# Two expert layers and the attention between them issued as one pipeline of twenty steps

**Profile.** How to read it: one execution, slowest core, us unless ns; L and a number is a source line. 1 busy time by engine, 2 the same in 40 slices (tenths; PEclk the granted TensorE clock), 3 DMA queues, 4 the chain that set the end, 5 groups by cost and what they waited for, 6 DMA issues and landing times. The chain is left out here.

```text
span 1464.7 us, 29706 instructions
## 1 busy us (share of the span) xinstructions
PE 1121.9 (77%) x10496; PEld 727.1 (50%) x10496; DVE 940.8 (64%) x2961; ACT 807.4 (55%) x1818; POOL 654.9 (45%) x679
## 2 busy tenths in 40 slices
PE   3798899974656789998986676466679889988753
PEld 2566676653123266555654554243235556655553
DVE  6578768763746677777636775666677778775321
ACT  4665655544146568777673344222567677866432
POOL 5334445455421336554445565321225545644452
PEclk9699999985579699889998989676978999989876
DMA  8000000001212344434222020202224444432223
GB/s 266 2 2 2 2 2 2 2 1 56 94 49 68 109 139 148 144 106 154 79 90 81 19 71 21 75 12 88 88 68 140 129 127 143 152 113 90 62 92 101
DMA packets 116337, 116.69 MB, mean 80 GB/s; under 512 B 9288, under 2 KB 100040, under 8 KB 116040
## 3 DMA queue, kind: packets, MB, share of 16 engines
q1 hardware_dynamic: 101488, 74.84, 16.6%
q0 software_dynamic: 11008, 36.81, 7.7%
q10 hardware_dynamic: 3696, 3.15, 0.7%
HBM read 73.01 MB, written 42.15 MB: 79 GB/s over the span
## 5 line engine op out<-in xcount | busy, mean ns | idle before, releaser
L2275 DVE TENSOR_REDUCE NM<-bank 128x2 f32<-128x512 f32 x512 | 339.7, 686 | 176.9 <-PE bank L1717 172.9
L1236 ACT ACTIVATE PBS<-bank 128x512 f32<-128x512 f32 x512 | 294.1, 601 | 208.7 <-PE bank L1711 204.9
L1711 PE MATMUL bank<-QS,KS 50*128 50x256 bf16 x1024 | 199.2, 296 | 100.2 <-DVE NM L2275 38.8
L871 POOL TENSOR_TENSOR rs<-ve,half 128x4 f32<-128x4 f32 x88 | 91.3, 1038 | 385.9 <-DVE ve L2182 281.3
L1717 PE MATMUL bank<-KS,QS 48*128 48x256 bf16 x1024 | 210.0, 310 | 26.8 <-DVE NM L2275 17.2
L1711 PEld LDWEIGHTS bank<-QS,KS 50*128 50x128 bf16 x1024 | 68.1, 98 | 229.3 <-issue 115.3
L1689 PE MATMUL bank<-PBS,V 128*32 128x256 f32 x2048 | 158.4, 433 | 1.4 <-ACT PBS L1236 1.4
L980 POOL DMA_INDIRECT scr_x<-XS,POS x64 | 63.7, 996 | 81.8 <-DVE POS L2237 62.9
L1717 PEld LDWEIGHTS bank<-KS,QS 48*128 48x128 bf16 x1024 | 67.3, 100 | 56.8 <-DVE NM L2275 40.7
L1689 PEld LDWEIGHTS bank<-PBS,V 128*32 128x32 f32 x2048 | 57.8, 118 | 59.0 <-issue 31.5
L1211 ACT ACTIVATE HB<-bank,W 128x128 f32<-128x128 f32 x256 | 74.1, 389 | 19.2 <-PE bank L1650 18.9
(11 more groups left out here) (321 smaller groups left out, 2533.0 us busy)
## 6 DMA issues: line engine op xcount, KB each, us to landing
QS<-scr_q SPq DMA_DIRECT2D x64, 192.0 KB
KS<-scr_k SPq DMA_DIRECT2D x56, 192.0 KB
XD<-scr_x SPq DMA_DIRECT2D x16, 448.0 KB
scr_q<-PQ SPq DMA_DIRECT2D x32, 192.0 KB, 2.0
scr_k<-PQ SPq DMA_DIRECT2D x28, 192.0 KB, 2.1
scr_q<-PQ SPq DMA_DIRECT2D x32, 128.0 KB, 1.9
scr_y<-YB SPq DMA_DIRECT2D x16, 256.0 KB, 2.3
scr_k<-PQ SPq DMA_DIRECT2D x28, 128.0 KB, 1.9
```

What stands on the lines that cost most here:

```text
L871: pool.tensor_tensor(rs_[:, :], ve_[:, :], half[:, 0:ve_.shape[1]], ALU.pow).then_inc(rstd_sem, 1)
L1236: act.activation(PB[i % PB_SLOTS][:, :, :], bank[1 + i % 2][:, :].rearrange("p (k t) -> p k t", k=2), ACT.Exp).then_inc(A.e, 1)
L1711: last_s = pe.matmul(bank[1 + s % 2][:, k * T:(k + 1) * T], KS[1 - par][r, b, s // 2, k * P:(k + 1) * P], QS[1 - par][r, b, s // 2, :], st ...
L2275: dve.tensor_reduce(NM[:, 2 * b + qt, h:h + 3:2], bank[3 + i % 2][:, :].rearrange("p (u t) -> p u t", u=2), AX_X, ALU.max, negate=True).th ...
```

**Old kernel.**

| | us or share |
|---|---|
| median of three runs (lowest to highest) | 1472.92 (1471.34 to 1474.75) |
| span of the profiled execution | 1464.7 |
| PE busy | 1121.9 us, 77% |
| DVE busy | 940.8 us, 64% |
| ACT busy | 807.4 us, 55% |
| POOL busy | 654.9 us, 45% |
| mean granted PE clock, share of full | 0.862 |

**Computes.**

```python
x = x + 0.5 * _L0_ffn_ref(_layernorm(x), ...)
x = x + _L0_attn_ref(_layernorm(x), ...)          # gated linear attention
x = x + 0.5 * _L0_ffn_ref(_layernorm(x), ...)
x = x + 0.5 * _L1_ffn_ref(_layernorm(x), ...)     # expert layer
x = x + _L1_attn_ref(_layernorm(x), ...)          # attention over 256 tokens
x = x + 0.5 * _L1_ffn_ref(_layernorm(x), ...)     # the same expert layer again

def _L1_ffn_ref(src, ...):                        # 16 heads of width 8, 4 experts
    q, k, v = heads(src @ Wq + bq), heads(src @ Wk + bk), heads(src @ Wv + bv)
    attn = softmax(q @ k.T * HEAD_DIM ** -0.5) @ v @ Wo + bo
    x = _layer_norm(src + attn, ln1_g, ln1_b)
    expert_idx = remainder(floor(x @ router_w + router_b), 4)
    ff_out = relu(x @ W1[e] + b1[e]) @ W2[e] + b2[e]    # e = expert_idx of each token
    return _layer_norm(x + ff_out, ln2_g, ln2_b)

def _L1_attn_ref(x, ...):
    values, k, q = _proj_ln(x, Wv, ...), _proj_ln(x, Wk, ...), _proj_ln(x, Wq, ...)
    return softmax(k @ q.T) @ values + x
```

**Modification.** Both expert layers become one pipeline of UNITS = 16 units (pairs 0 to 7, and the same pairs again), with twenty steps instead of twice twelve. A unit of the second layer starts its preparation in step 7 of the whole and so on. The attention of pair p is cut into about 35 items, each with a slot of its own, shifted by one step (32 slots) a pair. Products other than the scores and weighted sums take banks 0, 6 and 7 in turn, and one waits at issue for the last reader of its bank (`room`, `held`). Several buffers go: ZN, ZG, YG, EN, EG, qkr, the second RAW and the KQV and YX copies; their work is done in place, and YV, RAW and kqT get buffers of their own. Loops over pairs at the end are written out. The arithmetic of a unit or a pair is the same.

```diff
-    61: ((1, "norm"), (0, "exp"), (2, "turn"), (2, "raw"), (0, "main"), (3, "pre")),
-    ...
+UNITS = 2 * PAIRS
+ATTN = {"a_stats": 155, "a_rstd": 154, "a_scale": 157, "a_yx": 155, "a_turn": 161, "a_yt": 161, "a_proj0": 164,
+      "a_proj1": 165, "a_proj2": 168, "a_proj3": 170, "a_raw0": 164, "a_raw1": 165, "a_raw2": 167, "a_raw3": 170,
+      "a_rawst": 171, "a_rawrs": 165, "a_norm": 176, "a_vg": 177, "a_kT0": 178, "a_kT1": 180, "a_kc0": 178,
+      "a_kc1": 180, "a_s0": 181, "a_s1": 186, "a_max0": 183, "a_max1": 186, "a_exp0": 184, "a_exp1": 190,
+      "a_pT0": 186, "a_pT1": 191, "a_pc0": 186, "a_pc1": 191, "a_av": 194, "a_fin": 194}
+BANKS = {"x_turn": 6, "q": 7, "k": 6, "v": 0, "m0T": 0, "m1T": 6, "sums0": 0, "sums1": 7, "anT": 6, "wo": 0,
+      "ranks": 0, "xd0": 6, "xd1": 7, "up0": 6, "up1": 6, "up2": 6, "up3": 6, "up4": 6, "up5": 6, "up6": 6,
+      "down0": 7, "down4": 7, "a_turn": 7, "a_proj0": 0, "a_proj1": 6, "a_proj2": 0, "a_proj3": 0, "a_kT0": 6,
+      "a_kT1": 6, "a_s0": 0, "a_s1": 0, "a_pT0": 6, "a_pT1": 6, "a_av": 0}
+def place_items():
+    ...
+    for name, slot in ATTN.items():
+        for p in range(PAIRS):
+            due.setdefault(name, {})[SLOTS_H * p + slot] = p
+            at_bank[name, p] = BANKS.get(name)
+    ...
+SLOTS_ALL = range(0, SLOTS_H * (UNITS + 4))
-            experts_steps(engine, experts, beside_experts, 0)
-            ...
-            experts_steps(engine, last, beside_last, 0)
+            for g in SLOTS_ALL:
+                layers(g)
```

On PE, one of the attention's pieces before and after:

```diff
-                    if piece == "main":
-                        pe.wait_ge(V.e, q * 4 + 4)
-                        for u in range(2):
-                            for t in range(TP):
-                                last = pe.transpose(bank[pair_bank(q) + u][:, t * P:(t + 1) * P], PA[:, t, u * P:(u + 1) * P],
-                                                    ident)
-                            last.then_inc(V.pT, 1)
-                        pe.wait_ge(V.pc, q * 2 + 2)
-                        ...
+                def room(b):
+
+                    if b in held:
+                        pe.wait_ge(*held[b])
+                    return bank[b]
+                ...
+                    for b in range(2):
+                        if (p := due(f"a_pT{b}", g)) is not None:
+                            at = AT_BANK[f"a_pT{b}", p]
+                            pe.wait_ge(V.e, 4 * p + 2 * b + 2)
+                            to = room(at)
+                            for t in range(2):
+                                for u in range(2):
+                                    last = pe.transpose(to[:, (2 * t + u) * P:(2 * t + u + 1) * P],
+                                                        PA[:, 2 * b + t, u * P:(u + 1) * P], ident)
+                            last.then_inc(V.pT, 1)
+                            held[at] = (V.pc, 2 * p + b + 1)
```

More of the change, by code:

```diff
@@ new lines @@
+BANKS = {"x_turn": 6, "q": 7, "k": 6, "v": 0, "m0T": 0, "m1T": 6, "sums0": 0, "sums1": 7, "anT": 6, "wo": 0,
[3 rows of a table added]
+FIRST_BANKS = {"x_turn": 0, "q": 0, "k": 0, "v": 0}
+LAST_BANKS = {"up1": 4, "up3": 4, "up5": 4}
+IN_ORDER = (("divide0", "divide1"), ("copy0", "copy1"), ("sums0", "sums1"), ("xd0", "xd1"), ("xt0", "xt1"),
[7 rows of a table added]
+def place_items():
+    due, at_bank = {}, {}
+    for back, names in BACK.items():
+        for name in names:
+            for c in range(UNITS):
+                n = c + back
+                slots = START if n < 0 else AT if n < UNITS else TAIL
+                due.setdefault(name, {})[SLOTS_H * n + slots[name]] = c
+                special = FIRST_BANKS if n < 0 else LAST_BANKS if n >= UNITS + 2 else {}
+                at_bank[name, c] = special.get(name, BANKS.get(name))
+    for name, slot in ATTN.items():
+        for p in range(PAIRS):
+            due.setdefault(name, {})[SLOTS_H * p + slot] = p
+            at_bank[name, p] = BANKS.get(name)
+    for name in due:
+        assert list(due[name].values()) == sorted(due[name].values()), name
+    when = {(name, c): g for name in due for g, c in due[name].items()}
+    for names in IN_ORDER:
+        turns = [when[name, c] for c in range(UNITS) for name in names if (name, c) in when]
+        assert turns == sorted(turns), names
+    for c in range(UNITS):
+        assert when["max0", c] < SLOTS_H * (c + 1) and when["max1", c] < SLOTS_H * (c + 1) + SLOTS_H // 2
+        for last, first in (("key1", "z"), ("key4", "key0"), ("place3", "key4"), ("x_moments", "x_stats"),
+                            ("z_moments", "z_stats"), ("acc_moments", "acc_stats"), ("place3", "place0")):
+            assert c + 1 == UNITS or when[last, c] < when[first, c + 1], (last, first)
+        for first, then in (("x_stats", "x_moments"), ("z", "z_stats"), ("z_stats", "z_moments"), ("acc", "acc_stats"),
+                            ("acc_stats", "acc_moments"), ("acc_moments", "x_add"), ("acc_rstd", "eg"), ("z_rstd", "xs")):
+            assert when[first, c] <= when[then, c], (first, then)
+    for p in range(PAIRS):
+        for first, then in (("a_stats", "a_scale"), ("a_scale", "a_rawst"), ("a_rawst", "a_norm"), ("a_norm", "a_fin"),
+                            ("a_rstd", "a_yx"), ("a_yx", "a_rawrs"), ("a_rawrs", "a_vg")):
+            assert when[first, p] < when[then, p], (first, then)
+    return due, at_bank
@@ L400, in program @@
         Z = sb("Z", [P, TP, P], scope=late)
-        ZN = sb("ZN", [P, TP, P], scope=late)
-        ZG = sb("ZG", [P, TP, P], scope=late)
+        YV = sb("YV", [P, TP, P], scope=late)
+        RAW = sb("RAW", [P, TP, 3, P], scope=late)
+        kqT = [sb(f"kqT{i}", [P, N], scope=late) for i in range(2)]
+        PAT1 = sb("PAT1", [P, N], scope=late)
         with ExitStack() as shared:
@@ L441, in program @@
         FY, FYT, XB = boxes[0:2], six[2:4], boxes[4:6]
[L442 to L448, removed]
+        YVT = W[:, 0:N]
+        PAT = (R[:, 0:TP, :].rearrange("p r c -> p (r c)"), PAT1[:, :])
         st12 = sb("st12", [P, 12, 6])
@@ L669, in stages, with run_phases @@
         def stages(n):
[L670 to L685, removed]
+            return [0 <= n - back < UNITS for back in (-1, 0, 1, 2, 3, 4)]
+        def run_phases(engine, phases, layers):
             def issue(table, at, step):
@@ L689, in issue @@
                     step(q, q % 2, piece)
-            first, mixing, second = begin("ffn"), begin("linear"), begin("ffn")
-            experts, attention, last = begin("experts"), begin("attn"), begin("experts")
+            first, mixing, second = phases["ffn"](0, 1), phases["linear"](0, 2), phases["ffn"](1, 3)
             def beside_linear(n, i):
@@ L855, in _, with move_max @@
-            for name, run, xp in schedule:
-                if name == "experts":
-                    experts(run, xp)
-            with sp.Fori(0, PAIRS) as n:
+            def move_max(c, b):
+                written, loaded, par = (A.mwr0, A.mwr1)[b], (A.ml0, A.ml1)[b], c % 2
+                sp.wait_ge((A.m0ev, A.m1ev)[b], c + 1)
+                sp.dma_start(scr_m[b].rearrange("s h t -> h s t"), MH[b][:, :, :]).then_inc(written, 16)
+                sp.wait_ge(written, 16 * c + 16)
+                for a in range(2):
+                    r = 64 * a + SLOTS * D1
+                    sp.dma_start(QS[par][r:r + 2, b, :, :],
+                                 scr_m[b].rearrange("s (g a) t -> a s g t", a=2)[a]).then_inc(loaded, 16)
@@ new lines, in store_results, with load_sorted @@
+            def store_results(c, late):
+                sp.wait_ge(E.yused, 2 * c + (1 + late))
+                if c > 0 and not late:
+                    sp.wait_ge(E.back, 64 * c)
+                at = slice(EXPERTS * P, BLOCKS * P) if late else slice(0, EXPERTS * P)
+                blocks = slice(EXPERTS, BLOCKS) if late else slice(0, EXPERTS)
+                sp.dma_start(scr_y[at, :].rearrange("(b p) c -> p b c", p=P), YB[:, blocks, :]).then_inc(E.ystored, 16)
+            def load_sorted(c):
+                sp.wait_ge(E.scattered, 64 * (c + 1))
+                if c > 0:
+                    sp.wait_ge(E.turned, 2 * c)
+                sp.dma_start(XD[:, :, :], scr_x.rearrange("(b p) c -> p b c", p=P)).then_inc(E.sorted, 16)
@@ new lines, in _ @@
+            for n in range(-1, UNITS + 4):
+                pre, mx, att, post, exp, fin = stages(n)
+                if fin:
+                    store_results(n - 4, 1)
+                if att:
+                    move_max(n - 1, 1)
+                if exp:
+                    load_sorted(n - 3)
+                if pre:
+                    move_parts(n + 1, 0)
+                if mx:
+                    move_max(n, 0)
+                if exp:
+                    store_results(n - 3, 0)
+                if pre:
+                    move_parts(n + 1, 1)
+                if n == 0:
+                    sp.wait_ge(A.ones, 1)
+                    for b in range(2):
+                        for a in range(2):
```

(204 more changed lines are left out.)

1208 lines of the change are left out of this document (422 added, 786 removed), and 36 rows, old and new, of tables (AT, BACK, IN_ORDER, START).

**After the run.** The edit saved 5.9% of the run time.

The changed kernel took 1384.99 us (median of four runs, 1373.31 to 1390.82) against 1473.84 us before. The ratio is 0.9406 with a 95% interval of 0.9366 to 0.9446: 6% faster, some 89 us. The profiled execution took 1388.31 us, its span is 1386.5 us.

What follows compares the result with a forecast made beforehand. PE sets the pace of full steps; no engine bounds the stretch between the layers. Joining removes 225 us and attention returns 112: 1473 - 225 + 112 = 1360 us, range 1325 to 1405.

Steps and rivals of the forecast that it cites:

- the joining: From step 8 of the first layer to step 3 of the second: 367.4 us become three full steps, 142 us; 225 us go.
- A step with attention: Eight of the thirteen full steps: each asks about 58 us of PE, with 3 us of PE idle time 61 us.
- 14 us of attention: In each of eight steps, a pair's attention adds 14 us, an upper bound on work; eight times 14 is 112 us.
- a full step without attention: In the joined pipeline, each full step was taken at 47.3 us, the mean of the old kernel's two full steps.
- The way to the other side: In attention steps, about ten engine changes stall every engine's order; a pair costs 31 us, total 1496 us; slower 0.05.
- the bound: PE's attention work moved into the eight steps: at most 113 us, 14 a pair.

**Why the prediction was right and where it missed.**

**The main cause, and the forecast had it.** The stretch between the layers had PE 62% busy for 243 us, and joining the layers replaces 367 us (from step 8 of one layer to step 3 of the next) by three more full steps. Putting the draining and refilling back, with all else of the change kept, gave 1508.7 us against 1385.0: 124 us. That needs the cut into small items: with the layers joined but the items lumped at three places a step, the kernel took 1516.6 us and an attention step 75.7 us instead of 60.2. Neither part alone gains anything over the 1474 us before; together they gain 89 us. The forecast counted the joining and took the spreading for granted.

**A step with attention was forecast at 61 us and lasted 60.2.** The length was right, its parts were not, and that they made up for each other is luck. The forecast added 14 us of attention to 47.3 us. Leaving the attention out shortened the eight steps from 60.2 to 55.6 us only, so a pair costs 4.6 us there, 9 less than forecast, on a step that is 8 us longer. With the fetch of expert weights issued later a step without attention lasts 51.4 us and one with it 64.3: a pair then costs 12.9 us, close to the 14, but 4.1 of these come of the later fetch, which lengthens the attention steps.

**The term that was mis-sized: a full step without attention.** It was put at 47.3 us; the five of them (steps 3, 4, 13, 14 and 15) took 49.2, 55.9, 55.3, 54.0 and 46.3, together 261 us for 236.5. The forecast carried the old step over without asking what the new slot table did to it. It issues three fetches of expert weights on POOL ahead of the remainder of the queries (a subtraction whose result DVE casts); in step 13 DVE waits 3.5 us for that, and PE then 1.95 us for a score maximum behind it. Right after that wait PE's granted clock lies at the lower level for 7 us. With six slots of the full steps' table put back to their old values, the fetch among them, the step had neither that wait nor the lower clock and lasted 50.2 us instead of 55.3. With the attention left out and only the fetch moved back behind the remainder, the cast's wait, before 3.6 to 4.4 us, was 0.6 us at most, a step fell from 55.6 to 51.4 us and the kernel from 1347.2 to 1301.1 us. That is half of what such a step lasts beyond 47.3 us; the other half, 4 us, is not located. The Trainium skill says in "PSUM — Partial Sum Buffer", section "Engine vs sequencer instructions", that the queues of ScalarE, VectorE and GpSimdE are strictly first in, first out. The trace agrees: the cast stood 3.49 us, and the score maximum behind it, whose products PE had begun at 1115.6 us and ended by 1116.0, started only at 1120.1, as the cast ended.

**It is a trade, not a slip.** With the fetch back at its old slot and the attention kept, steps 13 and 14 fell to 53.3 and 49.4 us, but the attention steps rose from 60.2 to 64.3 and the kernel took 1406 us. With the six slots, the fetch among them, as they were before the change, it took 1402. So the new table suits the eight steps that carry attention and charges the five that do not.

**The balance.** In steps 3 to 15 the forecast had 8 x 61.3 + 5 x 47.3 = 727 us and 742.1 were measured, 15 more. Step 3 began at 516.3 us instead of 502.0, 14 more, which the forecast did not have. The end took 128 us as before. As a span the forecast is then 502 + 727 + 128 = 1357 us, and these 29 us separate it from the profiled execution's 1386.5. The later start is not explained: step 0's first score maximum came at 374.5 us instead of 368.3, and the kernels with the layers apart, with lumps and without attention, which have the same code up to there, began step 3 at 517.0, 521.2 and 514.0 us.

**The way to the other side did not happen, but exists.** It was priced as a pair costing 31 us in its step. With lumps a step grew by 75.7 - 47.3 = 28 us, and the kernel was indeed slower than before, at 1516.6 us.

**What to carry to other kernels.**

Two pipelined layers with a third between them are worth joining when the stretch between is bound by no engine, but the work that moves into the full steps must be cut so that no engine stands still for the next link of a chain; measure both parts, since here each alone was a loss. When a slot table changes along with the work, price a step without the new work too: here three transfers issued early on POOL held one subtraction, by it DVE for 3.5 us, and then PE. And a cost found by leaving work out (4.6 us a pair) belongs to one order of issue; with another order the same work cost 12.9 us.

**What the runs showed of the hardware.**

The granted clock of PE rose when work was added. The eight steps with attention have 0.99 (of the levels 1.2 and 2.4 GHz almost always the higher), and no wait of its weight loads for the score products was longer than 1.3 us; the same steps with the attention left out have 0.87, with such waits of up to 4.3 us. PE's busy time grew by only 420.8 - 372.8 = 48 us for eight pairs, 6 us a pair, although the forecast had found up to 14 in a stretch with a clock of 0.81. The attention's own products take 87 us of these eight steps, 11 us a pair, so the bound held. But the other products, 3360 in both kernels, take 344 us instead of 372.8 (some 10 us of the two overlap). The weighted sums show it, with the attention and without (line view):

```profile
L1629 PE MATMUL bank<-PBS,V 128*32 128x256 f32 x1024 | 69.1, 387 | 0.0
L1629 PE MATMUL bank<-PBS,V 128*32 128x256 f32 x1024 | 85.5, 462 | 0.0
```

The four runs of the changed kernel also line up by their mean granted clock: 1373.3 us at 0.907, 1381.7 at 0.903, 1388.3 at 0.896 and 1390.8 at 0.891. In step 13 of the changed kernel, which holds almost no attention, the order can be read: PE was busy 0.73 of 3 us, and then its clock fell to 0.51 for 7 us. Whether waiting leads the clock in the other steps too was not tried.
